# Attention on one core: TensorE's and ScalarE's loops over the head pairs written out, and the last weighted sum moved behind work of the next pair

### What is the reference?

```python
def attention(x, causal):                 # H = 16 heads of width 8, T = 1024
    q, k, v = heads(x @ Wq.T), heads(x @ Wk.T), heads(x @ Wv.T)
    logits = einsum('bhqd,bhkd->bhqk', q, k) * 8 ** -0.5
    if causal:
        logits = where(triu(k=1), -max, logits)
    attn = softmax(logits)                # exp(l - max) / sum
    return merge(einsum('bhqk,bhkd->bhqd', attn, v)) @ Wo.T

x = x + layernorm(attention(layernorm(x), causal=True))
x = x + layernorm(x_ + shared_mlp(x_) + top2_of_16_experts(x_))      # x_ = layernorm(x)
x = x + layernorm(attention(layernorm(x), causal=False))             # heads cut in another order
x = x + layernorm(three_quantised_blocks_with_gelu(layernorm(x)))
```

### What does the change do?

TensorE's and ScalarE's hardware loops over the pairs become Python loops, so that all 32 pairs stand in the program one after another; the loops of VectorE, GpSimd and SyncE stay. The first half of a pair's last weighted sum stands behind the first slot of the next pair, as before; the second half now stands behind the next pair's second slot. ScalarE's copy of the sums moves from behind the next pair's second exponential to behind its fourth.

```diff
@@ -677,11 +677,20 @@
                     act.activation(by_head(Pr[kt % 4])[:, a, c:c + n], at.bank[e][:, 0:n], ACT.Exp)\
                         .then_inc(at.exp_done.handle, 1)
 
-                def pair(it, u, last):
-
-                    p = it * RING + u
+                def take_sums(p):
+
+                    act.wait_ge(at.pv_done.handle, at.pv_done.at(p, TB))
+                    s = at.ctx_stored[p % 2]
+                    act.wait_ge(s.handle, s.at(p // 2, 0))
+                    act.activation(cst[p % 2][:], pv, ACT.Copy).then_inc(at.ctx_evac.handle, 1)
+
+                def pair(p, last):
+
+                    u = p % RING
                     e = 0
                     for kt, blocks in enumerate(at.steps):
+                        if kt == 1 and p:
+                            take_sums(p - 1)
                         for i in range(len(blocks)):
                             if e >= 2:
                                 weights(p, kt, i, e)
@@ -691,19 +700,13 @@
                     if not last:
                         weights(p + 1, 0, 0, 0)
                         weights(p + 1, 0, 1, 1)
-                    act.wait_ge(at.pv_done.handle, at.pv_done.at(p, TB))
-                    s = at.ctx_stored[u % 2]
-                    act.wait_ge(s.handle, s.at(it * 2 + u // 2, 0))
-                    act.activation(cst[u % 2][:], pv, ACT.Copy).then_inc(at.ctx_evac.handle, 1)
 
                 maxima_copy(0, 0)
                 weights(0, 0, 0, 0)
                 weights(0, 0, 1, 1)
-                with act.Fori(0, PAIRS // RING - 1) as it:
-                    for u in range(RING):
-                        pair(it, u, False)
-                for u in range(RING):
-                    pair(PAIRS // RING - 1, u, u == RING - 1)
+                for p in range(PAIRS):
+                    pair(p, p == PAIRS - 1)
+                take_sums(PAIRS - 1)
 
 
             act.wait_ge(const_made.handle, 1)
@@ -1173,9 +1176,13 @@
                         if kt:
                             side_by_side(p, u, kt, 0, second, last)
                             weigh(p, u, kt - 1, 0)
+                        elif p:
+                            weigh(p - 1, (u - 1) % RING, TB - 1, 0)
                         side_by_side(p, u, kt, 1, second, last)
                         if kt:
                             weigh(p, u, kt - 1, 1)
+                        elif p:
+                            weigh(p - 1, (u - 1) % RING, TB - 1, 1)
                         if kt == TURN and not last:
                             turn_maxima(p + 1, (u + 1) % 2, at.exp_done.at(p, at.before[None] + 1))
                     if third is not None:
@@ -1184,8 +1191,9 @@
                     if not last:
                         pe.wait_ge(at.mrow_ready.handle, at.mrow_ready.at(p + 1, 32))
                         side_by_side(p + 1, (u + 1) % RING, 0, 0, third)
-                    weigh(p, u, TB - 1, 0)
-                    weigh(p, u, TB - 1, 1)
+                    else:
+                        weigh(p, u, TB - 1, 0)
+                        weigh(p, u, TB - 1, 1)
 
                 for u in range(2):
                     s = at.loaded[u]
@@ -1200,11 +1208,8 @@
                 pe.wait_ge(at.loaded[2].handle, at.loaded[2].at(0, 16 * LOADS))
                 pe.wait_ge(at.mrow_ready.handle, at.mrow_ready.at(0, 32))
                 side_by_side(0, 0, 0, 0, (0, 2))
-                with pe.Fori(0, PAIRS // RING - 1) as it:
-                    for u in range(RING):
-                        pair(it, u, True, True, False)
-                for u in range(RING):
-                    pair(PAIRS // RING - 1, u, u < 2, u < 1, u == RING - 1)
+                for p in range(PAIRS):
+                    pair(p // RING, p % RING, p + 2 < PAIRS, p + 3 < PAIRS, p == PAIRS - 1)
 
 
             with pe.Fori(0, ROUNDS) as it:
```

### Where does the old version spend its time?

The page is one execution under the profiler, slowest core; times in us unless marked ns, Lnnn a source line. Parts: engine busy times, 40 slices in busy tenths (PEclk is TensorE's granted clock), DMA queues, the critical chain, the costliest instruction groups (busy, mean ns, idle before and its releaser), DMA issues.

```text
span 1915.8 us, 43755 instructions
## 1 busy us (share of the span) xinstructions
PE 1555.1 (81%) x14368; PEld 640.0 (33%) x14376; DVE 1344.5 (70%) x1884; ACT 1162.8 (61%) x2355; POOL 170.5 (9%) x416
## 2 busy tenths in 40 slices
PE   3588988898999489747975699999999999975655
PEld 2344444444444244334432122222222222213332
DVE  3656767676674344664456798999989989907776
ACT  4346767676676232243223398898988989973444
POOL 4300000000010000020001000000000000000000
PEclk9669989899897679977996699999999999997878
DMA  4421111111110300032003111111101101021000
GB/s 109 144 46 35 33 33 32 35 30 34 28 39 11 92 1 1 1 47 54 0 0 45 23 30 25 29 27 24 32 25 30 26 24 32 15 51 45 10 12 22
DMA packets 104540, 63.63 MB, mean 33 GB/s; under 512 B 69600, under 2 KB 85168, under 8 KB 104336
## 3 DMA queue, kind: packets, MB, share of 16 engines
q1 hardware_dynamic: 100976, 57.46, 12.6%
q0 software_dynamic: 1616, 1.89, 0.4%
q10 hardware_dynamic: 1744, 1.45, 0.3%
HBM read 40.03 MB, written 19.92 MB: 31 GB/s over the span
## 4 chain that ended last, share of the span: by engine, by line
PE 62%; DVE 13%; SPq 9%; issue 7%; ACT 5%; DMA 3%; ACTq 1%; DVEq 0%; POOL 0%; POOLq 0%
PE bank L1153 21%; PE bank L1131 18%; PE bank L1280 3%; PE wide L1266 3%; SPq L443 3%; PE bank L1266 3%; SPq L404 3%; DVE negm L898 3%; PE wide L1099 2%; ACT Pr L677 2%; SPq L402 2%; DVE st L815 2%; DVE qk L881 2%; PE wide L1046 2%; DMA Qop<-mst 1%
## 5 line engine op out<-in xcount | busy, mean ns | idle before, releaser
L898 DVE TENSOR_REDUCE negm<-wide 128x1 f32<-128x1024 f32 (+3 forms) x896 | 952.7, 1104 | 201.5 <-PE wide L1080 145.6
L677 ACT ACTIVATE Pr<-bank 128x512 f32<-128x512 f32 (+3 forms) x1792 | 883.3, 552 | 219.3 <-PE bank L1080 106.4
L1131 PE MATMUL bank<-Qop,Kop 51*128 51x512 bf16 (+3 forms) x1984 | 572.7, 357 | 71.8 <-issue 44.1
L1099 PE MATMUL wide<-Kop,Qop 48*128 48x512 bf16 (+3 forms) x1792 | 553.9, 386 | 49.1 <-DVE negm L898 40.9
L1153 PE MATMUL bank<-Pr,Vop 128*32 128x256 f32 (+1 forms) x6912 | 563.5, 390 | 6.7 <-ACT Pr L677 4.5
L1131 PEld LDWEIGHTS bank<-Qop,Kop 51*128 51x128 bf16 x1984 | 146.6, 95 | 426.2 <-ACT Pr L677 312.1
L1153 PEld LDWEIGHTS bank<-Pr,Vop 128*32 128x32 f32 x6912 | 146.5, 110 | 245.5 <-issue 129.2
L1099 PEld LDWEIGHTS wide<-Kop,Qop 48*128 48x128 bf16 x1792 | 126.6, 95 | 106.3 <-DVE negm L898 80.9
L1046 PE MATMUL wide<-ident,xn 128*128 128x128 f32 x128 | 30.3, 422 | 107.7 <-DVE xn L833 107.7
L1080 PE MATMUL bank<-masks,identb 64*128 64x128 bf16 (+1 forms) x512 | 105.6, 214 | 0.0
L1080 PE MATMUL wide<-masks,identb 64*128 64x128 bf16 (+1 forms) x512 | 105.2, 214 | 0.0
(11 more groups left out here) (212 smaller groups left out, 1590.8 us busy)
## 6 DMA issues: line engine op xcount, KB each, us to landing
ctxT<-cst SPq DMA_DIRECT2D x256, 18.0 KB
scr_0q<-parts SPq DMA_DIRECT2D x4, 768.0 KB, 4.0
scr_0k<-parts SPq DMA_DIRECT2D x4, 768.0 KB, 5.3
Qop<-scr_0q SPq DMA_DIRECT2D x64, 48.0 KB
Kop<-scr_0k SPq DMA_DIRECT2D x64, 48.0 KB
scr_1q<-parts SPq DMA_DIRECT2D x64, 48.0 KB, 2.3
scr_1k<-parts SPq DMA_DIRECT2D x64, 48.0 KB, 2.3
Qop<-scr_1q SPq DMA_DIRECT2D x64, 48.0 KB
```

The lines of the kernel that those rows point to most:

```text
L677: act.activation(by_head(Pr[kt % 4])[:, a, c:c + n], at.bank[e][:, 0:n], ACT.Exp)\
L898: dve.tensor_reduce(negm[u % 2][:, heads[0]:heads[-1] + 1, qt], src, AX.X, ALU.max, negate=True)\
L1099: last = pe.matmul(w[:, 0:m], Qop[u][rows, tok(qt)], Kop[u][rows, c:c + m], start=True, stop=not diag)
L1131: last = pe.matmul(at.bank[e][:, c:c + n[par]], Kop[u][rows, tok(kt)], q, start=True, stop=not diag)
```

### What were the times without the change?

| | |
|---|---|
| time, median of three | 1912.02 us |
| profiled execution's own time | 1917.38 us |
| its span | 1915.8 us |
| PE busy | 1555.1 us (81%) |
| DVE busy | 1344.5 us (70%) |
| ACT busy | 1162.8 us (61%) |
| POOL busy | 170.5 us (9%) |
| instructions | 43755 |
| mean granted TensorE clock | 0.874 of full speed |
| chain that ended last | PE 62%, DVE 13%, SyncE's queue 9%, issue 7%, ACT 5%, DMA 3% |

### Faster or slower?

Change in run time: -3.4%.

The changed kernel takes 1848.88 us, the median of four executions (1842.36 to 1859.68), against 1914.54 us before (four executions, 1910.8 to 1918.87). The ratio is 0.9662, 95% interval 0.961 to 0.9714: 65.7 us less by the medians. The range of the prediction holds it, and the forecast of 1854 us lies 5 us above.

The account below looks back on a forecast made before the run. The prediction took TensorE to pace the second attention and SyncE's issues to limit the first. From 1912 us it took 25.7 (second attention), 27 (first) and 5 (new order), giving about 1854 us, range 1838 to 1878.

Parts of the forecast that it names:

- 58 were forecast: Both attentions: the gain predicted for the change, from loop turns written out in each and the new order.
- the loop's start is fetched again: Second attention, TensorE's loop turn: 2.89 us of "issue" read as the sequencer's fetch, the rest as slow restart behind it.
- The second attention, forecast 25.7 us: Second attention, paced by TensorE: writing out the loop removes six turns of 4.28 us, 25.7 us in all.
- The first attention, forecast 27 us: First attention: six turns written out give 4.5 us each, 27 us, as SyncE's chain takes part back.
- the 6.3 us: First attention: most that one turn can give, from a pair of 20.46 us against the next of 14.16.
- The new order, forecast 5 us, at most 10.5: Pair ends: exponentials fill ScalarE's 0.17 us idle before the copy; at most 0.17 x 62 = 10.5 us, 5 taken.
- The forecast's reason: Pair starts: the first weighted sum needs four exponentials and the copy, done one after another by ScalarE in either order.
- the stated most: New order: at most 0.17 x 62 = 10.5 us come back.
- The rival: Both attentions: straight code stalls TensorE about 1.2 us in each of 64 pairs, 77 us, ending near 1931; slower: 0.04.

### Why was the prediction right?

The main cause is the turn of the loops. With both engines' loops written out and nothing else changed the kernel took 1849.56 us, against 1913.7 before and 1848.88 for the whole change, so 64 of the 66 us are the loops'. The new order alone, with the loops kept, brought 10.9 us, and on top of the written-out loops 4 to 5 us by the ratios to before (0.9662 against 0.9684, and 0.964 against 0.9666 when both were run again), with intervals that overlap. That the sum came within 5 us of the measured time is in part luck: in the profiled executions the two attentions gave 83 us where 58 were forecast, and other code took 14 us back.

**Where the loops cost.** The prediction read that TensorE stands still for 2.9 us at each turn of its loop of four pairs while the loop's start is fetched again, and restarts slowly. The traces bear out both. The page lists transfers of the kind "instruction" on two queues, 16 KB a packet on q8 and 8 KB on q14. The first lines are of before, the second of the kernel with both written out:

```profile
q8 instruction: 141, 2.31, 0.5%
...
q14 instruction: 63, 0.52, 0.1%
```

```profile
q8 instruction: 107, 1.75, 0.4%
...
q14 instruction: 47, 0.38, 0.1%
```

With TensorE alone written out they are 107 and 63, with ScalarE alone 141 and 46. So q8 goes with TensorE's loop and q14 with ScalarE's, and the loops have more transferred although less code stands in the program. At all 18 turns of TensorE in the second attention (before, the loops in the new order, ScalarE alone written out) a packet on q8 starts within 0.6 us of the end of TensorE's last matmul and takes 0.9 to 1.6 us; TensorE starts again 1.48 to 1.71 us behind the packet's end. At ScalarE's six turns with TensorE alone written out a packet on q14 starts 0.38 to 0.45 us into the pause and takes 0.33 to 0.52 us, and ScalarE starts again 1.00 to 1.15 us behind its end. In straight code no pause goes with such packets: from 1160 to 1560 us there are 33 on q8 with both written out (46 before), and TensorE never waits there for nothing. That the packets at the turns hold the loop's start is an inference from these counts and times; what fills the time between a packet's end and the engine's next instruction, no run isolates. The slow restart is the granted clock: in the turn of the earlier trace rows it is 0.55 from 1325.28 to 1328.15 us and 0.58 up to 1329.10, where the first two sets of eight matmuls of the weighted sum take 0.89 and 1.01 us in the chain against 0.57 in those behind, at a clock of 1.00 again.

With TensorE in its loop and ScalarE written out, the six waits of the second attention remain (17.5 us in all) and the time stays at 1915.75 us. The prediction priced TensorE's turn alone. With TensorE alone written out the time was 1881.39 us, only half of the gain (its four executions lie between 1866 and 1893 us), and ScalarE then showed six pauses of about 2 us of its own in the second attention, 20 us with what they bring in their train. Both engines turn at the same pair boundary, their pauses (2.6 to 3.2 us on TensorE, 1.9 to 2.05 us on ScalarE) overlap, and the longer one hides the shorter; there, taking away only the shorter one gives nothing, only the longer one gives the difference, and both give all. In the first attention ScalarE's turn didn't come forward. As the change writes out both, the sum didn't suffer from this.

**The second attention, forecast 25.7 us: 33.6 us by the loops alone.** The six turns were priced with one boundary, 22.95 less 18.67 us, 4.28 us each. By the copies of the sums, the six pairs with a turn took 23.7 us on average in the kernel before (23.0 to 24.5) against 18.50 us with both loops written out, 5.2 us each or 31 us; the other pairs gained about 0.1 us each. The whole is 33.6 us (607.0 to 573.3). The boundary taken was the cheapest of the six. What differs is largely the lower clock behind the pause: the granted clock over the pair was 0.93 in this cheapest one (23.0 us) and 0.85 to 0.86 in the other five (23.3 to 24.5 us). With TensorE alone written out the same 2.0 us pause of ScalarE made the pair 20.75 us long where the granted clock held at 1.00 and 22.17 us where it fell to 0.92.

**The first attention, forecast 27 us: the size came close.** Written out in the old order it took 471.7 us instead of 502.1, 30.4 us less. The forecast was that SyncE's issues would then set the pace and keep part of the 6.3 us by which a pair with a turn was longer than the next. That is so in part: the pairs with a turn took 18.7 us on average and then 15.2, 3.6 us less each or 21 us, and the remaining 9 us came from the pairs between, some of which had taken 16.5 to 16.8 us; a good part of the pairs now take 14.1 to 14.8 us, the pace of twelve loads, four stores and two maxima on SyncE's queue. TensorE waits at 21 pair boundaries, 20.2 us together, and each of these waits ends 1.28 to 1.37 us behind SyncE's second issue for the next pair's maxima. The profile calls them "issue" and its chain shows almost nothing of SyncE, which is why they have to be told by this distance.

**The new order, forecast 5 us, at most 10.5: the size fits on top of the loops, with a term missing in the first attention.** The forecast's reason was that the first weighted sum of a pair needs four exponentials and the copy in either order. It fits: TensorE now waits up to 0.4 us for the copy at the boundaries, and the pair fell from 18.50 to 18.45 us only, 2.3 us over the attention with its end. But VectorE, of which this reason says nothing, is busy for 18.3 of these 18.45 us and waits for nothing, so it too leaves hardly more to gain; no run separates the two. With the loops kept the order brought 10.9 us, a little over the stated most. Missing was TensorE's clock. In all five profiles with the old order (the kernel before among them) the last two intervals of the first attention took 19 to 20.4 us at a granted clock of 0.50 to 0.64; in all three with the new order they took 13.8 and 12.0 us at 1.00. That is 13 to 14 us in the trace. Why the clock holds with the one and falls with the other isn't settled: both have idle times of TensorE of 0.4 to 0.65 us at these boundaries. By the busy time it can't be told: with the old order the clock falls once the matmuls for VectorE's maxima, about a third of TensorE's work (553.9 of the 1690 us that its three largest groups took before), have ended, though TensorE is still shown as busy for 9.99 and 9.67 of 10 us; with the new order they have ended as well, TensorE is busy for 9.59 and 9.39 of 10 us, and the clock holds at 1.00.

**What lay against it.** Layernorms, projections, experts and the last stage, which the change doesn't touch, took 821.0 us in the profiled execution after and 806.7 before. In five others, of either order, they took 805.6 to 816.4. So the 83 us that the attentions gave came out as 69 us in the spans. It goes with the granted clock: between the attentions it was 0.78 after and 0.80 before, behind them 0.76 and 0.78, and TensorE was busy for 16 us longer there, VectorE and ScalarE for no more than 1.2 us. No run tells whether this clock is chance or follows from the order; the forecast had no such term, and it made up for the terms that were taken too small.

**The rival**, that straight code would stall in every pair (the 1.2 us was the author's estimate, from no row) and end near 1931 us, didn't come about: with both loops written out TensorE waits in the second attention only for ScalarE (4.5 us in 480 us) and VectorE (1.5 us), and never for nothing. In the first attention of the changed kernel it does show 25 waits labelled "issue" at the pair boundaries (0.2 to 1.6 us, 18.2 us together), which look like this rival; but each ends 1.28 to 1.33 us behind SyncE's second issue for the next pair's maxima, as the waits for that transfer did before. In the second attention the runs show no pause in straight code, 2.6 to 3.2 us at each of TensorE's turns and about 2 us at ScalarE's.

### What carries over to other kernels?

Look at what the turn of a long hardware loop costs. With four pairs in the body it was here 3 us on TensorE plus the lower clock behind it, together 5 us where TensorE sets the pace; it shows in the chain of waits as "issue", at equal distances. Not every "issue" is such a pause: a wait that always ends at the same distance behind a DMA's issue (here 1.28 to 1.37 us) is one for that transfer. Where several engines loop in step, write out all whose pauses meet: with one alone no more than the difference to the next longest may come back (here 32 us with TensorE's alone and nothing with ScalarE's, against 64 us with both). Price such a gap by the mean over all of its turns, not by one.

### What did the runs show of the hardware?

- At a turn of TensorE's loop a 16 KB packet of the kind "instruction" is transferred, and TensorE goes on 1.48 to 1.71 us behind its end (18 turns in three traces); from its last matmul to the next it stands still for 2.6 to 3.2 us.
- Once TensorE's turn was gone, ScalarE's of 2.0 us came forward in the second attention; VectorE's loop, which is still there in the changed kernel, shows no cost: all pairs of the second attention but the last two take 18.44 or 18.45 us.
- The granted clock can fall to half with TensorE over 90% busy by the profile and no idle time above 0.65 us: 570 to 600 us of the kernel written out in the old order. Moving half a weighted sum and a copy kept it at full, for 13 to 14 us over two pairs.
- Executions of one kernel spread by 10 to 27 us here (1897 to 1908 in ten with the loops in the new order, 1866 to 1893 in four with TensorE alone written out), as much as the lesser effects looked for, so that the part of the order in the whole change, 4 to 5 us by the ratios, isn't told from none.
